# Residual addition of three attention stages moved into the output product, with ScalarE writing the result back

**Profiler page.** The page is one execution under the profiler, slowest core; times in us unless marked ns, Lnnn a source line. Parts: engine busy times, 40 slices in busy tenths (PEclk is TensorE's granted clock), DMA queues, the critical chain, the costliest instruction groups (busy, mean ns, idle before and its releaser), DMA issues. The chain is left out here.

```text
span 1019.7 us, 19715 instructions
## 1 busy us (share of the span) xinstructions
PE 795.3 (78%) x7280; PEld 652.8 (64%) x7280; DVE 555.2 (54%) x1442; ACT 421.6 (41%) x917; POOL 389.6 (38%) x426
## 2 busy tenths in 40 slices
PE   3799658945995409999456989399999979959487
PEld 1587545724774308999356946378888857758366
DVE  4478352225893734444172076675555548949832
ACT  0466412213665305444167575432222246648300
POOL 4696262654633762554201055530000066337400
PEclk9999757967996558999667975589999989969769
DMA  9920133120001112220250232000000000000000
GB/s 352 371 84 2 45 96 107 34 61 1 3 3 42 60 50 57 59 57 28 74 195 1 56 86 63 1 1 1 1 0 0 1 1 3 3 1 1 1 11 31
DMA packets 34729, 52.06 MB, mean 51 GB/s; under 512 B 5688, under 2 KB 25807, under 8 KB 33618
## 3 DMA queue, kind: packets, MB, share of 16 engines
q1 hardware_dynamic: 29378, 41.34, 12.3%
q0 software_dynamic: 4608, 8.23, 2.7%
q10 hardware_dynamic: 656, 1.32, 0.3%
HBM read 34.36 MB, written 16.44 MB: 50 GB/s over the span
## 5 line engine op out<-in xcount | busy, mean ns | idle before, releaser
L1351 ACT ACTIVATE l2f_sg<-l2f_ps_g 128x512 f32<-128x512 f32 x64 | 38.2, 599 | 102.9 <-PE l2f_ps_g L168 102.9
L745 POOL DMA_INDIRECT l_tokens<-y_rows,l1f_where x40 | 40.4, 1010 | 62.1 <-DVE y_rows L915 54.5
L1405 PEld LDWEIGHTS l2f_ps_y<-late_w,l2f_h 128*128 128x128 f32 x512 | 61.9, 191 | 2.4
L1405 PE MATMUL l2f_ps_y<-late_w,l2f_h 128*128 128x128 f32 x512 | 62.1, 275 | 0.0
L384 POOL MEMSET l3a_vb<- 128x1152 f32 x4 | 4.5, 1172 | 145.7 <-POOLq L96 145.7
L1302 DVE SCALAR_TENSOR_TENSOR x<-l2f_ps_y,l2f_gate,x 128x128 f32 (+1 forms) x128 | 37.0, 346 | 36.5 <-PE l2f_ps_y L1405 36.4
L1290 DVE TENSOR_TENSOR l2f_h<-l2f_sg,l2f_ps_u 128x512 f32<-128x512 f32 x64 | 43.6, 686 | 21.7 <-PE l2f_ps_u L168 17.6
L2033 PE MATMUL l2a_ps_k<-l2a_qz,pe_rows 128*64 128x64 f32 x512 | 39.2, 335 | 13.4 <-ACT l2a_khop L1944 8.8
L2213 POOL DMA_INDIRECT pe_rows<-in_rpe,hops x32 | 31.5, 984 | 46.0 <-issue 26.8
L903 DVE TENSOR_TENSOR l1f_work<-l1f_sg,l1f_ps_u 128x384 f32<-128x384 f32 (+1 forms) x64 | 30.5, 485 | 31.8 <-ACT l1f_sg L991 25.2
L2033 PEld LDWEIGHTS l2a_ps_k<-l2a_qz,pe_rows 128*64 128x64 f32 x512 | 36.7, 172 | 14.8 <-issue 14.5
(11 more groups left out here) (490 smaller groups left out, 2402.3 us busy)
## 6 DMA issues: line engine op xcount, KB each, us to landing
l_weights<-in_L_experts SPq DMA_DIRECT2D x1, 6144.0 KB, 30.8
l_weights<-in_L_experts SPq DMA_DIRECT2D x1, 4096.0 KB, 12.8
late_w<-in_L_experts SPq DMA_DIRECT2D x1, 3072.0 KB, 12.1
l_slots_in<-pe_rows SPq DMA_DIRECT2D x1, 2580.0 KB, 39.6
l1f_rows<-l_slots_in SPq DMA_DIRECT2D x16, 129.0 KB, 2.2
l_tokens<-pe_rows SPq DMA_DIRECT2D x1, 2048.0 KB, 43.9
l2a_khop<-l_tokens SPq DMA_DIRECT2D x8, 256.0 KB, 4.5
l2a_work<-max_scratch SPq DMA_DIRECT2D x16, 128.0 KB, 3.2
```

The lines of the kernel that those rows point to most:

```text
L745: nc.gpsimd.indirect_dma_start(out=tokens, out_offset=bass.IndirectOffsetOnAxis(ap=where[0:n, ch % 8, a:a + 1], axis=0), in_=y[0:n, ch % 2 ...
L1351: nc.scalar.activation(sg[:, f % 2, :], ps_g[:, f % 2, :], ACT.Silu).then_inc(s["act_ready"], 1)
L1405: mm = nc.tensor.matmul(ps_y[:, e % 2, r], h[:, e % 2, f, r], w_down(e, f), start=f == 0, stop=f == NF - 1)
```

**Timings so far.**

- median of 3 runs: 1022.3 us (1021.21 to 1022.6)
- profiled execution, its own time: 1021.5 us
- its span in the trace: 1019.7 us
- granted TensorE clock, mean: 0.834 of full speed
- PE busy (matmul): 795.3 us, 78%
- DVE busy: 555.2 us, 54%
- ACT busy: 421.6 us, 41%
- POOL busy: 389.6 us, 38%

**Reference program.**

```python
def attention(xn, ctx):                    # 16 heads of 8, sequences of 64 tokens
    q, k, v = xn @ Wq + bq, ctx @ Wk + bk, ctx @ Wv + bv
    # layer 0 alone: rotary turn of q and k, and a causal mask
    w = softmax(q @ k.T / sqrt(8))         # per head and sequence
    return (w @ v) @ Wo + bo

x = x + attention(layernorm(x), ctx)       # layers 0, 1 and 3
```

**Change tried.** After the output projection a second product adds `x` (which already holds the bias) into the same PSUM accumulation, with the identity matrix as the stationary operand. VectorE's addition is gone; ScalarE copies Y back to `x` instead. The copy waits for VectorE's division of the next tile, so that the two don't read the bank together. `xnT` and `oT` become slices of one tile, and ScalarE copies both transposed tiles with one instruction, signalled by one semaphore.

```diff
-        xnT = sb(f"{tag}_xnT", [P, 2, P])
+        turned = sb(f"{tag}_turned", [P, 2, 2, P])
+        xnT, oT = turned[:, :, 0, :], turned[:, :, 1, :]
...
-        oT = sb(f"{tag}_oT", [P, 2, P])
...
+        XT_OT = ps_m[:].rearrange("p (a q) -> p a q", a=4)[:, 0:4:3, :]
...
@@ VectorE @@
-                def residual(t):
-                    dve.wait_ge(s["y_ready"], t + 1)
-                    if t + 1 < NT:
-                        dve.wait_ge(s["o_ready"], t + 2)
-                    dve.wait_ge(s["x_biased"], t + 1)
-                    nc.vector.tensor_tensor(xt(t), Y, xt(t), ALU.add).then_inc(s["x_ready"], 1)
-
...
-                    if live(i - 3):
-                        residual(i - 3)
@@ ScalarE, take_mix(i) @@
-                    if live(i + 3):
-                        nc.scalar.copy(xnT[:, (i + 3) % 2, :], XT).then_inc(s["xnT_ready"], 1)
-                    if live(i - 3):
-                        t = i - 3
-                        if t >= 2:
-                            act.wait_ge(s["y_ready"], t - 1)
-                        nc.scalar.copy(oT[:, t % 2, :], OT).then_inc(s["oT_ready"], 1)
+                    if live(i - 3) and i - 3 >= 2:
+                        act.wait_ge(s["y_ready"], i - 4)
+                    if live(i + 3) and live(i - 3):
+                        nc.scalar.copy(turned[:, (i + 3) % 2], XT_OT).then_inc(s["taken"], 1)
+                    elif live(i + 3):
+                        nc.scalar.copy(xnT[:, (i + 3) % 2, :], XT).then_inc(s["taken"], 1)
+                    elif live(i - 3):
+                        nc.scalar.copy(oT[:, (i - 3) % 2, :], OT).then_inc(s["taken"], 1)
@@ ScalarE @@
+                def take_residual(t):
+                    act.wait_ge(s["y_ready"], t + 1)
+                    if t + 1 < NT:
+                        act.wait_ge(s["on_ready"], t + 2)
+                    nc.scalar.copy(xt(t), Y).then_inc(s["x_ready"], 1)
+
...
                     if live(i - 1):
                         take_turned(i - 1)
+                    if live(i - 3):
+                        take_residual(i - 3)
                     if live(i):
                         exponential(i)
@@ TensorE, mix(i) @@
-                    if live(i + 2):
-                        pe.wait_ge(s["xnT_ready"], i + 3)
-                    if live(i - 4):
-                        pe.wait_ge(s["oT_ready"], i - 3)
+                    if i > -3:
+                        pe.wait_ge(s["taken"], i + 3)
@@ TensorE @@
                 def out_project(t):
-                    pe.wait_ge(s["oT_ready"], t + 1)
+                    pe.wait_ge(s["taken"], t + 7)
+                    pe.wait_ge(s["x_biased"], t + 1)
                     if t >= 1:
                         pe.wait_ge(s["x_ready"], t)
                     else:
                         pe.wait_ge(s["ybias_ready"], 1)
-                    nc.tensor.matmul(Y, oT[:, t % 2, :], wo, start=True, stop=True).then_inc(s["y_ready"], 1)
+                    nc.tensor.matmul(Y, oT[:, t % 2, :], wo, start=True, stop=False)
+                    nc.tensor.matmul(Y, ident, xt(t), start=False, stop=True).then_inc(s["y_ready"], 1)
```

More of the change, by code:

```diff
@@ L226, in attention @@
         XT, QT, OT = ps_m[:, 0:P], ps_m[:, P:3 * P], ps_m[:, 3 * P:4 * P]
+        XT_OT = ps_m[:].rearrange("p (a q) -> p a q", a=4)[:, 0:4:3, :]
         O, Y = ps_o[:, 0:H * (DH + 1)], ps_o[:, 256:256 + D]
         names = ("cleared", "zeroed", "kv_ps_ready", "kv_on_act", "kv_on_dve", "k_added", "ybias_ps_ready",
-                 "ybias_ready", "xn_ready", "mix_ready", "xnT_ready", "q_taken", "turned", "qT_ready", "oT_ready",
+                 "ybias_ready", "xn_ready", "mix_ready", "taken", "q_taken", "turned", "qT_ready",
                  "km_ready", "s_ready", "max_ready", "sub_ready", "exp_ready", "pT_ready", "prT_ready", "o_ready",
```

**Forecast.** The prediction took TensorE to bound the three attention stages. A loss of 2.8 us in layer 0 and 1.7 us in each of layers 1 and 3 summed to +6.2 us, forecast as 1028.3 us, between 1024.3 and 1033.5.

**Outcome.** Run time went up by 0.82%.

The changed kernel takes 1030.5 us (median of 4 runs, 1028.7 to 1031.4) against 1021.8 us for the kernel before in the same comparison: a ratio of 1.0082, with a 95% interval of 1.0065 to 1.0100. It is 8.7 us slower. The profiled execution took 1031.39 us, with a span of 1029.6 us against 1019.7 us before, so this pair of traces has 9.9 us to explain.

The account below looks back on a forecast made before the run.

Parts of the forecast that it names:

- TensorE bounds the stages: Three attention stages: TensorE is busy 51.97 of 53 us in layer 0, 45.7 of 48 us in layers 1 and 3.
- The product costs 0.22 us: Identity product on TensorE: two more float32 passes, 0.22 us a tile, from four query passes at 0.71 us and two at 0.49.
- VectorE's relief: Layers 1 and 3: losing VectorE's 0.28 us addition gives about 0.1 us a tile back, so 0.12 us stays, 1.7 us each.
- In layer 0 TensorE's 0.08 us of idle time: Layer 0: with 0.08 us idle a tile, nearly the whole 0.22 us enters, about 0.2 x 14 = 2.8 us.
- 14 steps were counted: Each attention stage: the cost was taken to show in about 14 steady steps.
- The longer way through ScalarE just fits: From Y through division and ScalarE's copy to the next weighing: just fits; otherwise a few tenths of a us a tile more.
- The strongest way to the other side: Layers 1 and 3: VectorE sets the pace, 7.8 us off against 2.8 lost in layer 0: 1017.3 us; over 0.2% faster: chance 0.08.

**Why the prediction was right, and where its sum fell short.**

The main cause: the added identity product is 0.22 us of work for TensorE in each of 48 tiles, and TensorE is what the attention stages wait for. With the product left out and all else changed (so that `x` lacks the attention's output), the kernel took 1021.1 us, a ratio to the kernel before of 0.998 (0.995 to 1.0009); with it, 1030.5 us and 1.0082; with it made twice, 1039.3 us and 1.0175. In the traces the steps and tails of the three stages took 181.7 us before the change, and then 182.2, 193.0 and 204.3 us with none, one and two products, so each product of 48 cost 0.22 to 0.24 us. With the product added and VectorE left to write the result back, the kernel took 1032.1 us (1.0097, 1.0064 to 1.013): nothing has to be moved to ScalarE for the loss to appear.

The prediction was 1028.3 us in a range of 1024.3 to 1033.5; measured were 1030.5 us. Its own sum, +6.2 us on the 1022.3 us before, gives 1028.5. Point by point:

- *TensorE bounds the stages, since it is busy 95 to 98% of them.* Right. The steps of layers 1 and 3 are 3.55, 3.77 and 4.00 us with none, one and two products, those of layer 0 4.20, 4.43 and 4.65 us.
- *The product costs 0.22 us, read from four passes taking 0.71 us where two took 0.49 us.* Right: its start lies 0.22 us after that of the product ahead of it. The difference of two records of unlike length was the right price, not the length of one (a pair of passes is shown as 0.39 us), because the passes overlap.
- *VectorE's relief gives some 0.1 us a tile back in layers 1 and 3.* The mechanism is right, and the size for a regular step nearly so: the kernel before alternates between 3.54 us, where TensorE has no gap, and 3.69 us, where the scores wait for VectorE's subtraction. In such a step of stage l1a of the kernel before, the subtraction ends at 284.40 and the scores' first weights load at 284.51, after 0.23 us without a load:

```profile
283.17 1.23 DVE L341 TENSOR_TENSOR l1a_pr<-l1a_ps_s,l1a_mx 128x1024 f32<-128x1024 f32 x1
...
284.51 0.27 PEld L564 LDWEIGHTS l1a_ps_s<-l1a_km,l1a_qT 32*64 32x64 f32 x16 [0.23 <-issue]
```

  With the product out and VectorE relieved, all regular steps are 3.55 us, 0.07 us under the mean of 3.62. But this is the mis-sized term: 0.1 us was taken for 28 steps, 2.8 us in all, and only 0.7 us came (steps of 147.2 us with the product left out, against 147.9 us). Spread over the 26 steps of the two layers, the relief was some 0.06 us each, 1.6 us in all, and three stretched steps took 1.0 us of that back: one in layer 1 and two in layer 3, longer by 0.28 to 0.40 us, in which ScalarE's copy of Y came late and the weighing started only after it. They are the same steps in all three traces in which ScalarE writes back, and in the other three they aren't stretched.
- *In layer 0 TensorE's 0.08 us of idle time takes up a little, so 0.2 us a tile enters.* It took up nothing: the step went from 4.20 to 4.43 us. That is 0.3 us missing.
- *14 steps were counted.* The product is made 16 times in a stage, and the last four, in the tail, are paid in full. That is 2 x 0.224 x 3 = 1.3 us missing.
- *The longer way through ScalarE just fits.* It fits in the regular steps, not in the tail, where TensorE has no scores and no mixing to do in between. The tails of the three stages grew by 1.2 us even without the product.

These four terms, 2.1 + 0.3 + 1.3 + 1.2 = 4.9 us, are nearly the 5.0 us from the +6.2 us predicted to the +11.2 us that the stages show. The measured total is 8.7 us, and that it lies as near to the forecast as 2.2 us is in part luck: in the profiled pair the rest of the span took 1.3 us less, with the first two steps of layer 0 longer by 1.4 us and the last stage shorter by 2.9 us, each at a clock granted differently. That last stage took 114.2 to 116.0 us in the traces of the changed kernel, of the one without the product and of the one with two, and 118.9 to 119.0 us in the other three, so it doesn't follow the product. The three with the shorter last stage are the three in which ScalarE writes back. With one trace of each kernel it isn't shown whether that is more than chance, and why the clock fell as it did stays open.

The tail of layer 1 shows the longer way. Before the change, the last transpose of an attention output and the weighing behind it:

```profile
310.30 0.30 PE L547 MATMUL l1a_ps_m<-consts,l1a_o 128*128 128x128 f32 x1 [0.83 <-DVE l1a_o L355]
310.54 1.11 PE L587 MATMUL l1a_ps_o<-l1a_vb,l1a_prT 128*64 128x18 f32 x32
```

After it, with ScalarE's copy:

```profile
318.62 0.27 ACT L489 COPY x<-l1a_ps_o 128x128 f32<-128x128 f32 x1 [0.18 <-DVE l1a_o L356]
318.67 0.30 PE L546 MATMUL l1a_ps_m<-consts,l1a_o 128*128 128x128 f32 x1 [0.84 <-DVE l1a_o L356]
...
319.02 1.11 PE L586 MATMUL l1a_ps_o<-l1a_vb,l1a_prT 128*64 128x18 f32 x32
```

The weighing starts 0.35 us after the transpose instead of 0.24, since it must find Y's bank free, and ScalarE's copy out of it ends only at 318.89. The copy in its turn has waited for VectorE's division of the next tile, which reads the same bank. The Trainium skill, PSUM — Partial Sum Buffer, section "PSUM bank collisions raise a hardware error", says that two engines reading one bank at once also collide. By that rule the wait can't be dropped; no run here shows such a collision.

*The strongest way to the other side, VectorE setting the pace of layers 1 and 3, with 7.8 us to win.* It does so in every second step, and then for 0.15 us. With its addition gone and no product added, the steps of all three stages were 0.7 us shorter, not 7.8.

The Trainium skill, PSUM — Partial Sum Buffer, section "The four PSUM rules", gives two ways to bring another value into a sum in PSUM: put it through TensorE by an identity product, or add it after the result is moved out. Here the first cost 0.22 us of TensorE's time for a tile of 128x128 float32, and the second 0.28 us of VectorE's, of which most was hidden behind TensorE; so the second was the cheaper one: moving from it to the first, with what else the change does, cost 8.7 us.

**What to carry to other kernels.**

Before moving an elementwise operation into a matrix product, look at which engine the stage waits for: a float32 identity product is no free ride on an accumulation, and on an engine without gaps it is paid in full, once for each tile, in the tail as well. Steps that alternate between two lengths can mean that two engines take turns as the limit, as here; easing one of them then won only the difference between the two lengths, 0.15 us, in every second step. Count how often an instruction runs from the program and not from the steady steps. And compare stage by stage: here stages with no added work differed by 1.4 and 2.9 us between two traces, by the clock that they were granted.

**What the runs showed of the hardware that was not expected.**

- In the layers without a rotary turn the same three steps were stretched in each trace in which ScalarE writes back (with two products a fourth, by 0.17 us). A stretched step and the regular one behind it, from the timeline of stage l1a of the changed kernel:

```profile
280.90 0.27 ACT L489 COPY x<-l1a_ps_o 128x128 f32<-128x128 f32 x1 [0.46 <-DVE l1a_o L356]
281.06 1.06 ACT L493 ACTIVATE l1a_pr<-l1a_pr 128x1024 f32<-128x1024 f32 x1
281.31 1.11 PE L586 MATMUL l1a_ps_o<-l1a_vb,l1a_prT 128*64 128x18 f32 x32 [0.21 <-ACT x L489]
...
284.67 0.27 ACT L489 COPY x<-l1a_ps_o 128x128 f32<-128x128 f32 x1 [0.18 <-DVE l1a_o L356]
```

  The copy at 280.90 started 0.46 us after ScalarE came free and 0.37 us after the division had ended (280.24 + 0.29), where it is 0.09 us at 284.67. What held it back the trace doesn't show, and it wasn't tried; the three steps cost 0.27 to 0.40 us each.
- A copy of 128x256 float32 out of PSUM took ScalarE 0.37 us, one of 128x128 took 0.27 us. Yet two small copies overlap, as in stage l1a of the kernel before:

```profile
275.62 0.27 ACT L478 COPY l1a_xnT<-l1a_ps_m 128x128 f32<-128x128 f32 x1
275.76 0.29 ACT L483 COPY l1a_oT<-l1a_ps_m 128x128 f32<-128x128 f32 x1
```

  The second starts 0.14 us after the first, and the two take 0.43 us from first start to last end: joining them saves 0.06 us.
